# Layer 0 of all 32 batches as fp32 matmuls of words instead of three f16 matmuls of halves

**Profiler page.** One profiled execution on the slowest core, in us unless ns is written; L12 is line 12 of the kernel. 1 busy time (PEld: TensorE's weight loads), 2 busy tenths in 40 slices (PEclk: granted clock), 3 DMA queues, 4 the chain that ended last, 5 costly groups with the idle time before them and its releaser, 6 DMA issues.

```text
span 1550.1 us, 22745 instructions
## 1 busy us (share of the span) xinstructions
PE 1471.4 (95%) x8904; PEld 763.8 (49%) x8904; DVE 684.1 (44%) x1558; ACT 560.1 (36%) x1013; POOL 106.8 (7%) x161
## 2 busy tenths in 40 slices
PE   3488999999999999999999999999999999999999
PEld 2245555555655565555555544444444444444444
DVE  4986668757876886677777510000000000000000
ACT  5576765546554656455565310000000000000000
POOL 0000000112111111111111000000000000000000
PEclk8699999999999999999999999999999999999999
DMA  9036666445455545554554294444444333343430
GB/s 335 25 104 204 233 209 226 153 150 194 162 175 177 203 152 169 170 189 147 170 193 145 88 342 158 125 125 126 125 126 125 125 125 124 124 125 125 125 124 36
DMA packets 89547, 242.47 MB, mean 156 GB/s; under 512 B 10306, under 2 KB 18242, under 8 KB 89186
## 3 DMA queue, kind: packets, MB, share of 16 engines
q1 hardware_dynamic: 79282, 209.50, 40.0%
q0 software_dynamic: 10160, 31.53, 6.6%
HBM read 135.74 MB, written 105.25 MB: 155 GB/s over the span
## 4 chain that ended last, share of the span: by engine, by line
PE 57%; DVE 2%; DMA 1%; issue 0%; ACT 0%; SPq 0%; POOL 0%; DVEq 0%; ACTq 0%
PE bank_x L631 18%; PE bank_z L631 14%; PE raw L631 10%; PE bank_y L631 7%; PE ps_ra L567 2%; PE raw L549 1%; PE bank_x L585 1%; PE bank_z L585 1%; DMA wall<-wT 1%; PE bank_y L585 1%; PE raw L585 1%; DMA out<-full 1%; DVE x_ring L1200 0%; SPq L325 0%; DVE comb L1306 0%
## 5 line engine op out<-in xcount | busy, mean ns | idle before, releaser
L631 PE MATMUL bank_x<-wall,comb 128*128 128x512 f16 x2304 | 526.8, 384 | 11.5 <-ACT out_sb L919 6.4
L631 PEld LDWEIGHTS bank_x<-wall,comb 128*128 128x128 f16 x2304 | 225.0, 99 | 278.6 <-issue 24.3
L631 PE MATMUL bank_z<-wall,comb 128*128 128x512 f16 x1536 | 343.2, 379 | 1.4 <-DVE comb L1298 1.1
L631 PEld LDWEIGHTS bank_z<-wall,comb 128*128 128x128 f16 x1536 | 149.6, 98 | 179.4 <-DVE comb L1298 1.6
L1357 DVE SCALAR_TENSOR_TENSOR out_sb<-bank_z,back,out_sb 128x512 f32<-128x512 f32 x32 | 23.9, 748 | 429.2 <-PE bank_z L585 429.2
L631 PE MATMUL bank_y<-wall,comb 128*128 128x512 f16 x768 | 177.4, 385 | 0.0
L631 PE MATMUL raw<-wall,comb 128*128 128x512 f16 x768 | 171.0, 379 | 2.4 <-ACT out_sb L914 2.4
L631 PEld LDWEIGHTS raw<-wall,comb 128*128 128x128 f16 x768 | 75.1, 98 | 93.3 <-issue 2.9
L631 PEld LDWEIGHTS bank_y<-wall,comb 128*128 128x128 f16 x768 | 73.8, 99 | 87.2 <-issue 4.5
L567 PE MATMUL ps_ra<-ra_parts,comb 128*128 128x136 f16 x1536 | 100.6, 227 | 12.5 <-DVE comb L1282 6.9
L501 POOL DMA_DIRECT2D w_spill<-wall x112 | 76.1, 682 | 519.5 <-DVE wall L1397 514.4
(11 more groups left out here) (164 smaller groups left out, 1261.5 us busy)
## 6 DMA issues: line engine op xcount, KB each, us to landing
x_spill<-comb SPq DMA_DIRECT2D x105, 512.0 KB, 4.1
comb<-x_spill SPq DMA_DIRECT2D x105, 512.0 KB, 3.5
x_ring<-x SPq DMA_DIRECT2D x64, 512.0 KB, 5.5
out<-out_sb SPq DMA_DIRECT2D x111, 256.0 KB, 4.2
w_spill<-wall POOLq DMA_DIRECT2D x112, 128.0 KB, 2.5
wall<-w_spill SPq DMA_DIRECT2D x7, 2048.0 KB, 10.3
wall<-wT SPq DMA_DIRECT2D x8, 1024.0 KB, 13.6
wall<-wT POOLq DMA_DIRECT2D x8, 1024.0 KB, 6.5
```

The source lines that it names most:

```text
L631: mm = nc.tensor.matmul(into[:], left, tile[:, right * NQ:(right + 1) * NQ], start=(opens and k == 0 and part + right == 0), stop=(k == KH ...
```

**Starting point.**

| what | value |
|---|---|
| median of 3 runs | 1550.6 us |
| the profiled execution, its own time | 1551.86 us |
| its span in the profile | 1550.1 us |
| PE busy | 1471.4 us (95%) |
| DVE busy | 684.1 us (44%) |
| ACT busy | 560.1 us (36%) |
| f16 layer 0 (L549), PE, 1344 matmuls | 81.3 us busy |
| high halves of x (L792), ACT, 112 instructions | 77.3 us busy |
| low halves of x (L1200), DVE, 112 instructions | 81.4 us busy |
| granted TensorE clock, mean | 0.979 of full speed |

**Computes.**

```python
def _L0_cond_ref(x, condition, weights):
    W = weights[condition]                       # one 128x128 matrix of 16 for each batch
    return jnp.einsum('bct,bcd->bdt', x, W)

def _L1_cond_ref(x, language_ids, W, Wr, A, B):
    base = jnp.einsum('btd,od->bto', x, W)       # 2048x2048
    logits = jnp.einsum('btd,ed->bte', x, Wr)    # 8 experts, bias, top 2, softmax -> gates
    ...
    h = jnp.einsum('btd,erd->bter', x, A)
    return base + 2.0 * jnp.einsum('bter,bte,eor->bto', h, gates, B)

x = x + _L0_cond_ref(x, itok_B_0_15, L0_cond_weights)   # x is (32, 128, 2048) fp32
x = x + _L1_cond_ref(x, itok_B_0_7, ...)
```

**Change tried.** Batches 4 to 31 take the form that batches 0 to 3 have. `split_x` is gone from ACT and DVE, DVE's `plain_x` (one add of the identity, 128x128) stands in its place; `x_scale`, `wc` and `wc_parts` and five semaphores are gone. The loads of x and of the matrix and the scratch of `bound_x` take, for all later batches, the waits and places that they had for the first ones.

```diff
@@ def load_matrix(b):
-                if 1 < b < PLAIN + 2:
+                if b > 1:
                     sp.wait_ge(raw_filled, 4 * (b - 1))
@@ def load_half(b, h):
-                if 2 < b < PLAIN + 2 and h == 0:
+                if b > 2 and h == 0:
                     sp.wait_ge(x_sums_in, 5 * b)
@@ def layer0(b, gs=range(4)):
-                    if b < PLAIN:
-                        pe.wait_ge(wc_made, b + 1)
-                        pe.wait_ge(x_loaded[b % 2], 32 * (b // 2) + 32)
-                    else:
-                        if g == 0:
-                            pe.wait_ge(wc_low_in, b + 1 - PLAIN)
-                        pe.wait_ge(x_low_in, n + 1 - 4 * PLAIN)
+                    pe.wait_ge(wc_made, b + 1)
+                    pe.wait_ge(x_loaded[b % 2], 32 * (b // 2) + 32)
...
                     for i in range(4):
-                        if b < PLAIN:
-                            mm = nc.tensor.matmul(raw[n % 3][:, i * P:(i + 1) * P], x_words(b, g)[:, i * P:(i + 1) * P],
-                                                  wc_in[:, b % 2, :], start=True, stop=True)
-                            continue
-                        for left, right in ((0, 0), (0, 1), (1, 0)):
-                            mm = nc.tensor.matmul(raw[n % 3][:, i * P:(i + 1) * P],
-                                                  x_part(b, g, left)[:, i * P:(i + 1) * P], wc_parts[:, b % 2, right, :],
-                                                  start=(left + right == 0), stop=(left == 1))
+                        mm = nc.tensor.matmul(raw[n % 3][:, i * P:(i + 1) * P], x_words(b, g)[:, i * P:(i + 1) * P],
+                                              wc_in[:, b % 2, :], start=True, stop=True)
@@ ScalarE
-                if b > PLAIN:
-                    act.wait_ge(x_low_in, 4 * (b - PLAIN))
...
-            def split_x(b):
-                ...
@@ def scale_x(b):
-                if b >= PLAIN:
-                    nc.vector.reciprocal(x_scale[:], x_pow[:]).then_inc(x_scale_in, 1)
@@ VectorE's list, all batches from 4 on
-            split_x(4)
+            plain_x(4)
...
-                split_x(2 * p + 3)
+                plain_x(2 * p + 3)
...
-                    split_x(2 * p + 4)
+                    plain_x(2 * p + 4)
@@ ScalarE's list, all batches from 4 on
-                split_x(2 * p + 3)
                 snap2(0, p)
...
-                if p + 2 < NP:
-                    split_x(2 * p + 4)
                 split_s3(p + 1)
```

More of the change, by code:

```diff
@@ L22 @@
 SPREAD = 4.0
-PLAIN = 4
 LORA_ROOM = 2.0 ** 16
@@ L79, in cond_resid_kernel @@
         wc_in = sb("wc_in", [P, 2, P], F32)
-        wc = sb("wc", [P, P], F32)
         wc_size = sb("wc_size", [P, P], BF16)
-        wc_parts = sb("wc_parts", [P, 2, 2, P], F16)
         ident = sb("ident", [P, P], F32)
@@ L101, in cond_resid_kernel @@
         x_pow = sb("x_pow", [P, 2], F32)
-        x_scale = sb("x_scale", [P, 2], F32)
         x_prod = sb("x_prod", [P, 2], F32)
@@ L132, in x_half @@
             return x_ring[:, u:u + 2, :]
-        def x_part(b, i, part):
-            return x_ring[:, (4 * b + i) % UNITS, :].bitcast(F16)[:, part * NQ:(part + 1) * NQ]
         def words(j):
@@ L200, in cond_resid_kernel @@
         x_step = sem("x_step")
[L201 to L205, removed]
         evac_in = sem("evac_in")
@@ L776, in bound_x @@
                 for i in range(4):
-                    idle = unused[:, i * NQ:(i + 1) * NQ] if b < 2 else x_ring[:, (4 * b + i // 2 + (6 if b <= PLAIN else 0)) % UNITS, :].bitcast(BF16)[:, (i % 2) * NQ:(i % 2 + 1) * NQ]
+                    idle = unused[:, i * NQ:(i + 1) * NQ] if b < 2 else x_ring[:, (4 * b + i // 2 + 6) % UNITS, :].bitcast(BF16)[:, (i % 2) * NQ:(i % 2 + 1) * NQ]
                     nc.scalar.activation(idle, x_words(b, i), ACT.Abs, accum_out=x_sums[:, i:i + 1]
@@ L1037, in _ @@
             snap5(0, 1)
-            split_a1(2, (A11,))
-            split_x(5)
-            split_a1(2, (A12,))
+            split_a1(2)
             bound_x(6)
@@ L1044, in _ @@
             split_a2(2)
-            split_x(6)
             split_s3(2)
@@ L1058, in _ @@
             next_bound(6)
-            split_x(7)
             snap2(0, 2)
@@ L1067, in _ @@
             split_s3(3)
-            split_x(8)
             split_a22(3)
@@ L1169, in scale_x @@
                     step(nc.vector.reciprocal(inv, both), x_step)
-                    nc.vector.tensor_scalar(evac[:], both_ones[:] if b < PLAIN else x_prod[:], inv, DOWN, ALU.mult,
+                    nc.vector.tensor_scalar(evac[:], both_ones[:], inv, DOWN, ALU.mult,
                                             ALU.mult).then_inc(evac_in, 1)
@@ L1185, in plain_x @@
                 nc.vector.tensor_tensor(wc_in[:, b % 2, :], wc_in[:, b % 2, :], ident[:], ALU.add).then_inc(wc_made, 1)
[L1187 to L1206, removed]
             def add_diagonal(i):
@@ L1613, in _ @@
             scale_x(5)
-            split_x(5)
+            plain_x(5)
             split_a1(2)
@@ L1622, in _ @@
             low_a21(2)
-            split_x(6)
+            plain_x(6)
             low_s3(2)
@@ L1638, in _ @@
             low_a1(3, A11)
-            split_x(7)
+            plain_x(7)
             low_a1(3, A12)
@@ L1651, in _ @@
             make_s1(3)
-            split_x(8)
+            plain_x(8)
             scale_next()
```

**After the run.** New time over old: 1.0111, so slower.

The changed kernel takes 1568.51 us (median of 4 runs, 1567.28 to 1569.05) against 1551.37 us (4 runs, 1549.33 to 1554.04): ratio 1.0111, 95% interval 1.0096 to 1.0126. That is 17.1 us more, where 11.4 us more was forecast (1562 us from 1550.6 us); the time lies inside the range of 1553 to 1573 us. The profiled execution took 1569.05 us, its span is 1567.3 us.

A forecast was written before the change was run, and what follows sets the result against it. The prediction took PE to bound the kernel between about 165 and 870 us, where layer 0 of batches 4 to 31 runs. It summed 1550.6 + 25 - 13 = 1562.6, rounded to 1562 us, with a range of 1553 to 1573 us.

The forecast's parts named there:

- +25 us on PE, counted in full: Layer 0 of batches 4 to 31: fp32 takes PE 3.58 us a batch against 2.68 us, 0.90 more for 28 batches.
- this kind of wait should go: Layer 0 of batches 4 to 31: PE's waits for ACT's copy behind `split_x`, the largest 3.68 us, should go.
- the one named: ACT's copy for M7 stood behind `split_x`, which had waited 7.28 us for DVE; PE waited 3.68 us.
- the rival: Experiments' theory B, layer 0 of batches 4 to 31: slower PE hides ACT and DVE, relief worth nothing; no chance given.
- -13 us: Between about 165 and 870 us: 9 of 12 us of PE's waits and 4 of 10 us of clock come back.
- 9 and 4: Between about 165 and 870 us: 9 us of PE's waits and 4 us of lost clock expected back.
- one scene: PE's 3.68 us wait for ACT's M7 copy; the 15 matmuls after took 6.09 us, costing some 2.7 us more.
- the sum: Whole kernel: 1550.6 + 25 - 13 = 1562.6 us, with the second half of the output untouched.

**Why the prediction missed the size, though not the direction.**

The main cause of the slowdown is TensorE's own work. An fp32 layer 0 takes PE 3.57 us for a batch, three f16 matmuls per block take 2.68 us, and PE bounds the kernel in the first half of the output (busy in 606.9 of the 608.4 us from layer 0 of batch 8 to that of batch 31); 28 batches make 25 us. With the changed kernel's layer 0 put to f16 matmuls of the same count and shapes as before, and still no halves made, the time was 1547.7 us against 1568.5 us, by ratios 22 us less (19 to 25). In PE's timelines 20.4 us of the difference lie between the starts of layer 0 of batch 4 and of batch 31, where the price is paid.

Against these 25 us some 19 us of waits and lost clock came back, while one new wait added 6 us and the start, unexplained, 5 us: that makes the 17 us by which the changed kernel is slower.

**The step "+25 us on PE, counted in full" held.** It was read from eight fp32 matmuls of the early batches (1.79 us) and one f16 batch (2.68 us) of the trace before. In PE's rows an fp32 matmul of 128x128 by 128 columns comes every 223 ns (3.57 us / 16), an f16 one every 55.8 ns (2.68 us / 48). So one fp32 matmul costs four f16 ones, and it replaced three.

The Trainium skill, "FP8 and Floating Point Precision", section "TensorE Precision Notes", puts true fp32 at four passes through the array; this trace agrees in time (223 against 55.8 ns), although it lists two records for each.

**The step "this kind of wait should go" held, and its cause was in the main the one named.** ACT's list had the making of halves, which waits for DVE, ahead of the copy for which PE's next product waits. Without it PE's waits from layer 0 of batch 8 to that of batch 31 fell from 11.9 to 1.5 us. That the slower PE merely hid ACT and DVE was the rival. Two runs speak against it: with the halves made again beside fp32 matmuls the kernel took 1586.1 us, 15.8 us more by ratios, and the waits came back (11.4 us); with f16 matmuls and no halves they stayed at 3.2 us. It keeps a small share: with PE at its old speed the relief shortened the stretch by 15.0 us, of the 18.7 us below.

**The term "-13 us" for waits and clock was too small for the main loop.** There the price of 23 batches is 20.9 us (23 x 0.91, half of the 1.83 us by which an undisturbed pair of batches grew, 53.08 against 51.25 us), yet the stretch from layer 0 of batch 8 to that of batch 31 grew by only 2.2 us. So 18.7 us came back: 10.5 us of idle time, and 8.2 us, the rest, put down to a better clock. The prediction had 9 and 4. It priced clock lost behind a wait from one scene and then wrote most of it off. In the kernel before, the lost clock is where the waits are (windows: stretch, its length, busy of PE, PEld, DVE, ACT, POOL, clock, DMA):

```profile
320.00:360.00 40.00, 36.32 (x234) 18.88 (x233) 25.39 (x57) 19.50 (x43) 5.49 (x8) 0.91 0.40 141
450.00:500.00 50.00, 47.80 (x350) 26.89 (x349) 34.16 (x88) 27.12 (x56) 9.58 (x14) 0.97 0.48 161
600.00:650.00 50.00, 47.02 (x326) 25.66 (x323) 35.88 (x85) 29.72 (x59) 8.38 (x13) 0.97 0.53 174
700.00:750.00 50.00, 48.37 (x359) 27.48 (x360) 36.94 (x92) 28.75 (x58) 8.07 (x12) 0.97 0.45 143
```

That is 40 x 0.09 + 3 x 50 x 0.03, about 8 us; the other windows of this stretch are at 1.00. Over the whole stretch the changed kernel is at 1.00.

In the changed kernel 24 matmuls right after a wait of 4.39 us took 7.03 us at a granted clock of 0.76, where they take 5.34 us undisturbed. The Trainium skill, "TensorE: Matmul & The Clock Gate", section "What's actually happening", says of TensorE that "the default state is throttled, and activity releases the throttle". The rows agree.

**The step that failed is the one that was missing: the sum had no term for a wait that the change adds.** The prediction read `split_x` out of the lists, and not the two widened waits in SyncE's list against their neighbours. The matrix load of batch 9 now waits for layer 0 of batch 7 and holds SyncE's queue (22.8 us for two loads, 2.05 us before), behind it a spill comes late, ACT stands 13.1 us for the spill's buffer, and PE 4.39 us for ACT, with 1.69 us more by the clock: 6.1 us. With that one load moved behind the loads of x of batch 9 the wait was gone and the kernel took 1560.6 us, 8.5 us less by ratios (4.6 to 12.4); 6.2 us of that show in PE's timeline at this place.

**What is left is the start.** The profiled executions of the kernel before and of the changed one differ by 17.2 us of span. In PE's timeline it splits into 4.9 us up to layer 0 of batch 4 (167.53 and 172.40 us), 10.0 us from there to batch 8 (four batches at 0.91 are 3.6, the new wait 6.1), 2.2 us to batch 31, and 0.1 us behind it. The 4.9 us aren't shown to be the change's. The kernel with the one load moved has the same instructions up to layer 0 of batch 4, and its profiled execution was there at 167.18 us; that of the kernel with f16 matmuls and no halves, the same up to there too, at 169.25 us. How much of such a difference is in the medians stays open.

So part of the forecast's nearness (12 us more by the sum, 17 us more measured) is luck. The wait that was left out (6.1 us) and the waits and clock that came back beyond the 13 us (5.7 us) nearly cancel, and in the profiled executions what is left of the miss is about the unexplained 4.9 us of the start. (The sum, 1562.6 us, was put down as 1562 us; 1563 us is nearer.)

**What to carry to other kernels.**

Price a change of number format on the engine that bounds the stage, start to start in the trace; freeing two engines that are not the bound is worth what the bound engine waits for them, with the clock that it loses behind each wait. Here that was 15 to 17 us from layer 0 of batch 8 to that of batch 31, for some 160 us of work taken off ACT and DVE over the whole kernel, less than the 21 us that TensorE paid in the same stretch.

When a wait in an in-order DMA queue is widened, read what stands behind it in the list: a load that is early enough in the loop may stand ahead of a store and a spill in the prologue.

**What the runs showed of the hardware.**

An fp32 matmul cost as much PE time as four f16 ones of the same shape (223 and 55.8 ns), at a granted clock of 1.00 in both traces (550 to 600 us).

After a wait of 4.39 us in the changed kernel PE's granted clock was 0.76 over the next 7.03 us, after one of 3.16 us in the kernel with halves made beside fp32 matmuls it was 0.53 over the next 6.31 us; the shorter wait cost the more clock (1.7 and 2.9 us). With the matrix load moved and the first of these waits gone, the same 24 matmuls ran at 1.00.

The same instructions reached the same matmul at 172.40, 169.25 and 167.18 us in three executions, in a start-up with several waits of PE of 2 to 10 us each. One profile of each kernel can't settle a difference of that size there.
